# Dequantising ahead of the first values, and filler matmuls in the first chunk, of an attention and feed-forward kernel

**Trace summary.** One profiled execution on the slowest core, in us unless ns is written; L12 is line 12 of the kernel. 1 busy time (PEld: TensorE's weight loads), 2 busy tenths in 40 slices (PEclk: granted clock), 3 DMA queues, 4 the chain that ended last, 5 costly groups with the idle time before them and its releaser, 6 DMA issues.

```text
span 904.6 us, 23874 instructions
## 1 busy us (share of the span) xinstructions
PE 772.6 (85%) x9953; PEld 562.3 (62%) x9953; DVE 510.2 (56%) x1013; ACT 438.3 (48%) x806; POOL 326.8 (36%) x290
## 2 busy tenths in 40 slices
PE   5306457766799999999999999999999999999898
PEld 5303323322278857876787778677857885787484
DVE  6987745554465646655574556456645663644421
ACT  1426355676365526662555455454635462655120
POOL 6732324555314530543064114412431352144220
PEclk9758655565599999999999999999999999999999
DMA  8900113222101011002100110011001100010000
GB/s 248 292 23 1 50 32 89 69 56 63 32 25 28 3 49 50 3 3 71 28 2 14 60 28 3 13 60 28 2 21 52 28 2 25 3 27 3 24 1 23
DMA packets 20702, 36.98 MB, mean 41 GB/s; under 512 B 3374, under 2 KB 7602, under 8 KB 20592
## 3 DMA queue, kind: packets, MB, share of 16 engines
q1 hardware_dynamic: 20604, 35.48, 13.5%
HBM read 26.56 MB, written 4.19 MB: 34 GB/s over the span
## 4 chain that ended last, share of the span: by engine, by line
PE 67%; DVE 15%; ACT 8%; issue 6%; DMA 2%; SPq 1%; DVEq 0%; ACTq 0%; POOL 0%
PE bank L511 16%; PE bank L526 13%; PE bank L482 9%; PE bank L492 9%; PE bank L644 4%; DVE nmf L1166 4%; PE bank L638 3%; PE bank L661 3%; ACT arena L849 3%; PE bank L619 2%; PE bank L459 2%; DVE arena L1094 2%; DMA arena<-in_L_xattn_Wo 2%; DVE arena L985 2%; PE bank L443 2%
## 5 line engine op out<-in xcount | busy, mean ns | idle before, releaser
L511 PE MATMUL bank<-arena,WGU 128*128 128x256 f16 (+1 forms) x2112 | 247.0, 274 | 1.4 <-DVE arena L709 1.4
L511 PEld LDWEIGHTS bank<-arena,WGU 128*128 128x128 f16 (+1 forms) x2112 | 206.2, 100 | 27.5 <-DVE arena L709 1.6
L1368 POOL TENSOR_TENSOR arena<-arena 128x512 f16<-128x512 f32 x128 | 147.0, 1173 | 190.5 <-ACT arena L856 190.5
L482 PE MATMUL bank<-arena,WT 128*128 128x256 f16 x768 | 91.3, 281 | 40.4 <-DVE arena L709 39.1
L526 PE MATMUL bank<-WD,arena 128*128 128x512 f16 (+1 forms) x528 | 121.1, 379 | 0.0
L849 ACT ACTIVATE arena<-bank,small 128x512 f32<-128x512 f32 x128 | 89.1, 776 | 58.3 <-PE bank L644 58.3
L1355 POOL TENSOR_TENSOR arena<-arena 128x512 f16<-128x512 f32 (+1 forms) x48 | 51.7, 1077 | 172.2 <-ACT arena L829 172.2
L482 PEld LDWEIGHTS bank<-arena,WT 128*128 128x128 f16 x768 | 76.9, 101 | 54.6 <-issue 43.1
L492 PE MATMUL bank<-WT,arena 128*128 128x512 f16 x384 | 88.0, 387 | 1.8 <-DVE arena L707 1.8
L526 PEld LDWEIGHTS bank<-WD,arena 128*128 128x128 f16 (+1 forms) x528 | 49.4, 98 | 53.2
L1166 DVE TENSOR_REDUCE nmf<-bank 128x8 f32<-128x512 f32 x128 | 79.4, 682 | 4.4 <-PE bank L619 4.2
(11 more groups left out here) (157 smaller groups left out, 1068.8 us busy)
## 6 DMA issues: line engine op xcount, KB each, us to landing
arena<-in_L_ffn_qweight_gu SPq DMA_DIRECT2D x8, 688.0 KB, 5.4
arena<-arena SPq DMA_DIRECT2D x32, 144.0 KB, 3.0
WT<-in_ctx SPq DMA_DIRECT2D x8, 512.0 KB, 15.1
arena<-in_ctx SPq DMA_DIRECT2D x8, 512.0 KB, 3.7
arena<-in_x SPq DMA_DIRECT2D x8, 512.0 KB, 3.6
out_y<-arena SPq DMA_DIRECT2D x16, 256.0 KB, 2.1
arena<-in_L_ffn_qweight_down SPq DMA_DIRECT2D x10, 256.0 KB, 3.4
arena<-in_L_xattn_Wk SPq DMA_DIRECT2D x1, 1024.0 KB, 6.6
```

The costliest lines, as they stand in the source:

```text
L482: mm = e.matmul(jb[:, g2 * TOK:(g2 + 1) * TOK], WT[:, w, sp, kb, g * P:(g + 1) * P], src[:, mp, kb, :], start=(n == 0), stop=(n == 11))
L511: mm = e.matmul(pb[0:m, i * TOK:(i + 1) * TOK], WGU[:, sp, kb, half * INTER + fb * P:half * INTER + fb * P + m], x2T[:, mp, kb, :], start= ...
L1368: e.tensor_tensor(phl[:, a, 1, :], pring[:, a, :], phl[:, a, 0, :], ALU.subtract).then_inc(S["p_lo"], 1)
```

**Old kernel.**

| | before |
|---|---|
| median of 3 runs | 905.43 us |
| the profiled execution's own time | 906.32 us |
| its span | 904.6 us |
| mean granted TensorE clock | 0.902 |
| busy: TensorE | 772.6 us (85%) |
| busy: VectorE | 510.2 us (56%) |
| busy: ScalarE | 438.3 us (48%) |
| busy: GpSimd | 326.8 us (36%) |

**Task.**

```python
x = x + cross_attention(layernorm(x), ctx, ctx)       # 32 x 64 tokens, width 512
x = x + feed_forward(layernorm(x))

# cross_attention: q, k, v = x @ W.T + bias as 16 heads x 8 x 4 superposed parts
qh, kh, vh = (a + 0.1 * amp * einsum('bhsdi,hij->bhsdj', a, interference) for a in (qh, kh, vh))
scores = einsum('bhqdm,bhkdm->bhqkm', qh, kh) / sqrt(8)
out = einsum('bhqkm,bhkdm->bhqdm', softmax(scores, axis=3), vh) @ Wo.T + bo

# feed_forward: 4-bit weights, gate and up 512 x 2752, down 1376 x 512
w = scales[g_idx] * (wq - (zeros[g_idx] + 1))
h = silu(x @ w_gate) * (x @ w_up)
out = h @ w_down
```

**Patch.** The pieces move from the slots of chunk 0 to five bursts ahead of it: behind the scales, behind the first and the second weight's low half, behind the keys and behind the values (6, 6, 8, 10 and 10 ticks). A tick starts one piece and carries on three or four earlier ones; pieces alternate between two pairs of banks, and the conversions alternate between ScalarE and GpSimd. The tables of scales and zeros are split in a wide layout and turned by DMAs, the copy of Wo goes from VectorE to ScalarE, the one-hot matrices from GpSimd to VectorE, and the loads get another order. In chunk 0 TensorE runs matmuls of 128 x 512 into the two banks of the feed-forward, whose results nobody reads, in each slot.

```diff
-TICKS = ND + 3
-FIRST_SLOT = 2
-TICK_ENDS = [0] * FIRST_SLOT + [TICKS * (k + 1) // (SLICES - FIRST_SLOT) for k in range(SLICES - FIRST_SLOT)]
-def ticks(slot):
-    return range(TICK_ENDS[slot - 1] if slot else 0, TICK_ENDS[slot])
+TICKS = ND + 5
+PLACES = ["scales", "w0", "w1", "keys", "values"]
+TICKS_AT = {"scales": 6, "w0": 6, "w1": 8, "keys": 10, "values": 10}
+assert sum(TICKS_AT.values()) == TICKS
+def ticks(place):
+    before = sum(TICKS_AT[p] for p in PLACES[:PLACES.index(place)])
+    return range(before, before + TICKS_AT[place])
...
-            if first:
-                for i in range(2, len(PIECES)):
-                    e.wait_ge(S["d_int"], units_before(i - 1))
-                    load_piece(e, i)
-            else:
+            if not first:
                 store(e, c - 1)
...
+            load_w(e, 1)
+            e.dma_start(scw, sc_gu.rearrange("g (r n) -> (g r) n", r=32)).then_inc(S["scw_loaded"], 16)
+            e.dma_start(zraww[0:32, :], qz_gu.rearrange("g (r n) -> (g r) n", r=8)).then_inc(S["zw_loaded"], 16)
             e.dma_start(zraw_d[0:GROUPS_D, :], qz_d).then_inc(S["z_loaded"], 16)
-            for w in WORDER:
-                e.dma_start(wraw[w], (Wq, Wk, Wv, Wo)[w].rearrange("(g p) n -> p g n", p=P)).then_inc(S[f"w_loaded{w}"], 16)
-                if w == WORDER[0]:
-                    e.dma_start(gidx_gu[0:96, :].bitcast(I32), gi_gu.partition_broadcast(96)).then_inc(S["gi_loaded"], 16)
-                    e.dma_start(gidx_d[0:96, :].bitcast(I32), gi_d.partition_broadcast(96)).then_inc(S["gi_loaded"], 16)
             e.wait_ge(S["sc_zeroed"], 1)
             for i in range(PARTS):
-                e.dma_start(scgu[32 * i:32 * i + GROUPS_GU, :], sc_gu).then_inc(S["sc_loaded"], 16)
                 e.dma_start(scd[32 * i:32 * i + GROUPS_D, :], sc_d).then_inc(S["sc_loaded"], 16)
-            for c in range(NCHUNK):
-                e.dma_start(cmax_st[:, c].rearrange("p (t n) -> p t n", t=TILES), c_d[c]).then_inc(S[f"ctxm_loaded{c}"], 16)
+            load_w(e, 2)
+            e.dma_start(gidx_gu[0:96, :].bitcast(I32), gi_gu.partition_broadcast(96)).then_inc(S["gi_loaded"], 16)
+            load_w(e, 0), load_w(e, 3)
+            for c in range(4):
+                load_ctx_max(e, c)
+            e.wait_ge(S["sc_zeroed"], 2)
+            e.wait_ge(S["wide_ready"], 1)
+            for i in range(PARTS):
+                for g in range(GROUPS_GU):
+                    e.dma_start(sc3_gu[32 * i + g:32 * i + g + 1, :], sc3w[32 * g:32 * g + 32, i, :]).then_inc(S["sc_table"], 16)
+            e.wait_ge(S["zwide_ready"], 1)
+            for g in range(GROUPS_GU):
+                e.dma_start(z_gu[g:g + 1, :], zw[8 * g:8 * g + 8, :]).then_inc(S["z_table"], 16)
+            for c in range(4, NCHUNK):
+                load_ctx_max(e, c)
             e.dma_start(cin, c_d[0]).then_inc(S["ctx_loaded"], 16)
             e.dma_start(xin, x_d[0]).then_inc(S["x_loaded"], 16)
             load_piece(e, 0)
             load_piece(e, 1)
+            e.dma_start(gidx_d[0:96, :].bitcast(I32), gi_d.partition_broadcast(96)).then_inc(S["gid_loaded"], 16)
             e.dma_start(bo_row[:, :], bo.partition_broadcast(P)).then_inc(S["bo_loaded"], 16)
+            for i in range(2, len(PIECES)):
+                load_next_piece(e, i)
+        def load_w(e, w):
+            e.dma_start(wraw[w], (Wq, Wk, Wv, Wo)[w].rearrange("(g p) n -> p g n", p=P)).then_inc(S[f"w_loaded{w}"], 16)
+        def load_ctx_max(e, c):
+            e.dma_start(cmax_st[:, c].rearrange("p (t n) -> p t n", t=TILES), c_d[c]).then_inc(S[f"ctxm_loaded{c}"], 16)
+        def load_next_piece(e, i):
+            e.wait_ge(S["d_int"], units_before(i - 1))
+            load_piece(e, i)
...
+            e.wait_ge(S["fold_evicted"], 4)
+            for t in range(TILES):
+                pe_transpose_tile(e, -1, f"cT{t}", cin, S["ctx_loaded"], 16)
+            pe_ticks(e, "scales")
+            pe_ticks(e, "w0")
+            pe_ticks(e, "w1")
+        def pe_ticks(e, place):
+            for n in ticks(place):
+                pe_dequant(e, n - 2)
+        def dq_banks(n):
+            return (JB[0], JB[1]) if n % 2 == 0 else (GB, UB)
...
+            reached(e, S["d_w"], n - 1)
+            e.matmul(scale[0:m, 0:cols], hot[0:64 + groups, pick], sc3[0:64 + groups, c0:c0 + cols], start=True, stop=True)
+            e.matmul(diff[0:m, 0:cols], hot[0:groups, pick], z[0:groups, c0:c0 + cols], start=True, stop=False)
+            e.wait_ge(S[f"d_conv{n % 2}"], n // 2 + 1)
+            e.matmul(diff[0:m, 0:cols], ident16[0:m, 0:m], wbf[n % 2][0:m, 0:cols], start=False, stop=True).then_inc(S["d_gathered"], 1)
...
+        def pe_keep_busy(e, k):
+            units = 8 if any(k == slot[3] for slot in IN_BATCH) else BUDGET[k]
+            for n in range(units):
+                if n % 2 == 0:
+                    e.matmul((GB, UB)[n % 4 // 2][:, :], WT[:, 0, 0, 0, 0:P], WT[:, 1, 0, 0, :], start=True, stop=True)
...
                 if first:
-                    for n in ticks(k):
-                        pe_dequant(e, n - 1)
+                    pe_keep_busy(e, k)
...
+                pe_ticks(e, "keys")
                 e.wait_ge(S["wlo_done"], 2)
                 for t in range(TILES):
                     pe_rows(e, 2, t, AB[2 + t], cxT, S["proj_done"])
+                pe_ticks(e, "values")
+                e.wait_ge(S["qk_evicted"], 2)
                 for i in range(TILES):
                     pe_transpose_tile(e, -1, f"xT{i}", xln, S["xln_ready"], i + 1)
                 e.wait_ge(S["wlo_done"], 3)
                 e.wait_ge(S["t_lo"], t_at(-1, "xT1"))
+                e.wait_ge(S["d_w"], ND)
...
             act_whi(e, 0)
             act_hi(e, -1, "cT0"), act_hi(e, -1, "cT1")
+            act_ticks(e, "scales")
+            act_ticks(e, "w0")
             act_whi(e, 1)
+            act_ticks(e, "w1")
+        def act_permute(e):
+            e.wait_ge(S["w_loaded3"], 16)
+            for g in range(KB):
+                for hh in range(2):
+                    for j in range(2):
+                        for a in range(2):
+                            at = (4 * hh + 2 * j + a) * 64
+                            ins = e.activation(wop[g][:, at:at + 64].rearrange("p (i q d) -> p i q d", i=KB, q=2),
+                                               ap(wraw[3][:, g], 0, P, 64 * hh + 32 * a + j, [(128, KB), (2, 2), (4, 8)]), ACT.Copy)
+            ins.then_inc(S["wo_permuted"], 1)
+        def act_ticks(e, place):
+            for n in ticks(place):
+                if n % 2:
+                    dequant_conv(lambda out, src: e.activation(out, src, ACT.Copy), e, n)
+                act_dequant_scaled(e, n - 2)
+                act_dequant_hi(e, n - 4)
...
                 act_whi(e, 2)
+                act_ticks(e, "keys")
             else:
                 act_hi(e, c, "x2T0"), act_hi(e, c, "x2T1")
             act_qk(e, c, 1, 1, 1)
             if first:
                 act_whi(e, 3)
-                act_scale_part(e, 1)
                 act_v_hi(e, c)
+                act_ticks(e, "values")
                 e.wait_ge(S["wlo_done"], 3)
                 act_hi(e, -1, "xT0"), act_hi(e, -1, "xT1")
-                act_scale_part(e, 2)
...
-            for i, w in enumerate(WORDER):
+            dve_tables(e)
+            dve_zeros_d(e)
+            for i in range(4):
+                w = WORDER[i]
                 e.wait_ge(S[f"w_loaded{w}"], 16)
-                if i == 3:
-                    for g in range(KB):
-                        for hh in range(2):
-                            for j in range(2):
-                                for a in range(2):
-                                    at = (4 * hh + 2 * j + a) * 64
-                                    ins = e.tensor_copy(wop[g][:, at:at + 64].rearrange("p (i q d) -> p i q d", i=KB, q=2),
-                                                        ap(wraw[3][:, g], 0, P, 64 * hh + 32 * a + j, [(128, KB), (2, 2), (4, 8)]))
-                    ins.then_inc(S["wo_permuted"], 1)
                 e.tensor_reduce(MX[:, w:w + 1], wraw[w], mybir.AxisListType.XY, ALU.max, apply_absolute_value=True).then_inc(S["wmax_done"], 1)
-            e.wait_ge(S["bias_evicted"], 1)
-            e.tensor_reduce(MX[:, 5:6], bqk[:, 0, :], AX_X, ALU.max, apply_absolute_value=True)
-            e.tensor_reduce(MX[:, 6:7], bqk[:, 1, :], AX_X, ALU.max, apply_absolute_value=True)
-            e.tensor_reduce(MX[:, 7:8], bv_row[:, :], AX_X, ALU.max, apply_absolute_value=True)
-            e.wait_ge(S["sc_loaded"], 32 * PARTS)
-            e.tensor_reduce(MX[0:GROUPS_GU, 8:9], scgu[0:GROUPS_GU, :], AX_X, ALU.max, apply_absolute_value=True)
-            e.tensor_reduce(MX[0:GROUPS_D, 9:10], scd[0:GROUPS_D, :], AX_X, ALU.max, apply_absolute_value=True)
+                if i == 1:
+                    e.wait_ge(S["bias_evicted"], 1)
+                    e.tensor_reduce(MX[:, 5:6], bqk[:, 0, :], AX_X, ALU.max, apply_absolute_value=True)
```

(176 more changed lines are left out.)

33 lines of the change are left out of this document (5 added, 28 removed).

**After the run.** Change in run time: -2.5%.

The kernel after takes 882.42 us (median of 4 runs, 881.02 to 883.53), beside 905.29 us for the kernel before on the same chip: a ratio of 0.9745, with a 95% interval from 0.9726 to 0.9765. The gain is 22.9 us. The profiled execution has a span of 881.7 us at a mean granted clock of 0.938.

A forecast was written before the change was run, and what follows sets the result against it. It took engine pace in the bursts ahead of chunk 0, then attention alone, as the bound: scores near 52 + 37 + 68 = 157, say 153; 153 + 72 = 225; 225 + 656 = 881 us. Predicted 880 us, range 860 to 899.

The forecast's parts named there:

- the sooner scales: Setup ahead of the scales: ready at 59.9 us before, they should come about 8 to 10 us sooner.
- the lifted clock: Chunk 0: fillers should lift TensorE's granted clock, 0.59 there before against 1.00 in the busy stretch from 280 us.
- the four stretches of the sum: Whole kernel: scales near 52 us, then 37 + 68 us less some overlap, chunk 0 at 72, the rest 656.
- the table work that leaves: Scales to first scores: its leaving, with some overlap, should shrink the present 49 us to about 37.
- the context loads as the bound: Setup ahead of the scales: these loads limit the gain of about 8 to 10 us.
- Scales to scores without the pieces: Between scales and first scores, pieces not counted: 49 us should shrink to about 37.
- the pieces in bursts: Ahead of chunk 0, over two pairs of banks: engines set the pace, some 68 us for 40 ticks.
- The overlap that the sum allowed for: Ahead of the first scores: 157 us less some overlap, taken as 153.
- The size of a tick: Bursts: VectorE, ScalarE and GpSimd work per piece gives 1.4 to 1.7 us; 1.7 was taken.
- Chunk 0 with attention alone: Chunk 0 without pieces: four batches of some 12 us plus start and tail, about 70 us; the sum adds 72.
- the slow loop of a piece: Chunk 0 before: 35 pieces pass one by one through one pair of banks, about 3.2 us each.
- The 656 us behind that should stay: From the end of chunk 0 to the kernel's end: 656 us, unchanged by the change.

**Why the prediction was right.**

The prediction said 880 us (860 to 899), faster; measured were 882.4 us. The direction and the size were right, and so were the sooner scales, the pace of the bursts and the lifted clock. But each of the four stretches of the sum missed by 5 to 13 us: two were too long by 18.5 us together and two too short by 19.2, so that the sum (881 us for a span of 881.7) came out within 1 us by luck.

**The main cause of the gain is the rebuilt setup.** With the setup of after alone, and the 35 pieces dequantised in chunk 0 through one pair of banks as before, the kernel took 884.5 us beside 905.5: 20.9 of the 22.9 us. By the two profiled executions, which lie 22.9 us apart, 13.7 us lie ahead of the scales (ready at 46.2 instead of 59.9 us) and 8.8 between the scales and the first scores (40.1 instead of 48.9). Chunk 0 (139.0 for 139.3) and all behind it (656.4 for 656.5) stayed. Of the 8.8 us between scales and first scores the prediction had only "the table work that leaves". The traces show where they were lost: beside GpSimd's wide subtractions of the scale tables VectorE took 6.65 us for one weight's low half and 6.8 for the values', and without them 2.35 and 1.35. The single parts of the setup were not tried apart.

**Ahead of the scales (predicted 8 to 10 us sooner, measured 13.1 in after).** The reason given was that Wo's copy and the narrow maxima (3.0 us) leave VectorE. The rows agree: the 32 copies cost VectorE 14.4 us and now cost ScalarE 6.6 us in a stretch where it had room. But the copy was not slow by itself, as the timeline of the kernel before shows (start us, length us, engine, line):

```profile
22.19 5.55 DVE L985 COPY arena<-arena 128x64 f32<-128x64 f32 x5 [1.35 <-DMA arena<-in_L_xattn_Wo]
...
22.76 4.86 POOL L1323 TENSOR_SCALAR WGU<-WGU 96x1376 f32<-96x1376 f32 x1
```

Most of VectorE's copies took 0.20 us; one of the five shown took 4.87 us and a later one 3.70, while GpSimd worked on the 96 x 1376 one-hot matrix with operations of 4.86 and 3.82 us. So moving the one-hot matrices away from GpSimd, which the change does too, is a rival cause of a part of this gain, and no run parts the two. The prediction named the context loads as the bound; the chain of after does run through the last of them (landing at 34.4 us), and the scales were ready 5 us sooner than the 52 us allowed for.

**Scales to scores without the pieces (predicted 37 us, measured 40.1) and the pieces in bursts (predicted 68 us less some overlap).** Without fillers this stretch takes 110.1 us in all, so the bursts add 70.0 us, 1.75 us for each of 40 ticks where 1.7 was taken. The overlap that the sum allowed for, 4 us, didn't show. The size of a tick was not well founded either. The prediction's figures add up to 1.39 us of VectorE, 1.54 of ScalarE and 1.45 of GpSimd, not to 1.7, and leave out TensorE, whose three matmuls of a piece took 1.70 us on average in the bursts, at a mean granted clock of 0.58 (mostly 1.2 GHz): more than any engine that was counted. What the bursts take at 2.4 GHz no run shows. That the bursts are quick only thanks to the second pair of banks was shown: with one pair the stretch was 161.9 us and the kernel took 930.6 us, 48.2 more.

**Chunk 0 with attention alone (predicted 72 us, measured 58.7).** This was the worst-sized term: four batches of 12 us, and 24 us for start and tail (the text says "about 70" and adds 72). The scores of the four batches start at 157.6, 167.5, 180.2 and 191.4 us, 11.3 us apart on average. Four such batches make 45 us of the 58.7, so start and tail took some 13.5 us, not 24; with TensorE at 1.00 the output projection took 5.2 us instead of 7.8. That the fillers lift the clock and pay for their own time was right: without them chunk 0 took 65.2 us at 0.64 granted clock (a mix of 1.2 and 2.4 GHz), with them 58.7 at 1.00 (2.4 GHz throughout).

**The move of the pieces itself is worth little.** Taken out of chunk 0 they save 139.0 - 65.2 = 73.8 us there and cost 70.0 us ahead of it: 3.8 us. The prediction's own sum had it so (139 us against 68 - 4 + 72, a gain of 3 us), though its text opened with the slow loop of a piece as if that were the matter. In chunk 0 before, that loop of 3.2 us ran beside the attention's waits and so cost 2.1 us a piece, not 3.2.

**"The 656 us behind that should stay": this step failed.** It took 665.4 us. Five turns of the loop over the chunks cost TensorE 1.8 us each in after and 0.2 to 0.3 before, 8 us together. Another 1.2 us came in the last feed-forward product, whose 264 matmuls took 31.7 us for 30.5 at a granted clock of 0.91 for 0.95; it took 31.8 us without fillers too, so it isn't theirs. The extra time at the turns hangs on where the loop lies in TensorE's instruction stream: with 90 idle matmuls more in the setup the same kernel took 874.7 us, and the kernel without fillers went from 882.4 to 896.7 us with 88 of them. So the kernel gives back with the fillers' instructions (8 us) all that their clock wins (6.5 us), and its time without them is the same, 882.4 us. With quick turns the move of the pieces and the fillers together are worth 9.8 us (874.7 beside 884.5 with the setup alone).

The traces tie the slow turns to the loading of instructions. At all five of them two packets of the instruction queue start within 0.3 us, 2.0 to 2.5 us ahead of the pause; in the kernel before, one packet starts there and the next 3.6 to 4.0 us later. In the kernel with one pair of banks two of the five turns are slow, though all run the same instructions, and only these two have the pair of packets. Where TensorE stops after 11 matmuls, a packet starts within 0.6 us of the stop, and the matmuls go on 1.2 to 1.5 us after its end.

The Trainium skill, "Runtime: NRT & Kernel Launch", section "Instruction fetch mechanics", says that instructions come by DMA in blocks of 16 KiB, 256 instructions, and that a taken branch whose target isn't in the current window stalls on a fetch. The runs agree: the instruction queue has 85 packets in before and in the kernel without fillers, 92 in after, 91 in both kernels that stop after 11 matmuls (with 88 fillers, and without fillers but with 88 idle matmuls in the setup) and in the one with one pair of banks, and 87 in after with 90 idle matmuls more, at about 16 KB a packet (1.51 MB in 92); counting a load and a multiplication for each matmul, the 332 instructions of 166 fillers slowed the turns, and 512 with the 90 idle matmuls, two such blocks, restored them.

By terms: 46.8 + 110.8 + 58.7 + 665.4 = 881.7 us, for 52 + 101 + 72 + 656 = 881 predicted. The first and third were 18.5 us too long, the second and fourth 19.2 us too short. That they cancel is luck.

**What to carry to other kernels.**

When work is moved to another stage, compare what it will cost there with what its absence saves at the old place: a loop of 3.2 us a piece that ran beside another chain cost only 2.1. Equal times do not mean that a part does nothing; look at the stations of the profile, as a gain and a loss may cancel. And after any change to the length of an unrolled stretch ahead of a loop, compare the issue time at the loop's turn: some 90 idle matmuls in a stretch where the engine waits anyway made the kernel with fillers 8 us quicker and the one without them 14 us slower. And when one engine's operation looks slow, see what GpSimd does beside it before you move it.

**What the runs showed of the hardware.**

- The turn of TensorE's loop cost between 0.1 and 0.4 us and, at other places of the stream, 1.7 to 1.9 us or a stop of 1.8 to 2.7 us after 11 matmuls. With the same loop body the time from chunk 1 to the end differed by up to 15.5 us (656.4 and 671.9 us).
- At each pause of 1.7 to 1.9 us two instruction packets had started within 0.4 us of each other, 2.0 to 2.6 us ahead of it, and taken 1.3 to 2.2 us each; at the quick turns there was no such pair.
- The pauses were not the same at every turn of one kernel: with one pair of banks two of five turns cost about 1.8 us and three 0.2 to 0.3. Why the queue loads two blocks at once at some turns was not settled.
- VectorE's 128 x 512 subtraction of two SBUF operands took 3.4 us beside a wide GpSimd operation and 0.69 us without one. The Trainium skill, "GPSIMD Engine Reference", section "Specifications", says that GpSimd's SBUF interfaces are shared with VectorE and that instructions with two SBUF inputs contend; the traces agree.
- Most of VectorE's copies of 128 x 64 took 0.20 us, beside some of GpSimd's operations too; two took 4.87 and 3.70 us while a GpSimd operation on 96 x 1376 of 4.86 or 3.82 us ran.
- 88 matmuls of 128 x 512 in the gaps of chunk 0 held its granted clock at 0.89 to 0.92, 166 at 1.00, none at 0.59 to 0.67; the time from first scores to chunk 1 was 59.2, 58.7 and 65.2 us.
